# Cross-attention block on eight cores: one pool of PSUM banks, one fixed order, raw queries in the last blocks

### Which function is being tuned?

```python
# sequence length 64, D = 128, 16 heads of 64
def layer0(q, k, v, ...):
    qn, kn, vn = _ln(q, ...), _ln(k, ...), _ln(v, ...)
    attn = einsum('bhte,bhse->bhts', qn@Wq, kn@Wk) + rel_bias[idx]
    p = softmax(attn / sqrt(64))
    x = q + (p @ (vn@Wv)) @ fc_w.T + fc_b
    h = _ln(x, ln2_g, ln2_b)
    return x + gelu(h @ W1.T + b1) @ W2.T + b2
def layer1(X, F):          # X = context, F = output of layer 0
    nX, nF = _layernorm(X), _layernorm(F)
    h = gelu(attention(nF, nX, nX) @ fc1_w.T + fc1_b)       # hidden width 4
    cross = h @ fc2_w.T + fc2_b
    nc = _layernorm(cross)
    return nF + gamma2 * (cross + gamma1 * attention(nc, nc, nc))
y = layer1(ctx_1024, layer0(x, ctx_1024, ctx_1024, ...))
```

### What was edited?

The two kernels differ almost everywhere in form, as all waits are now stated by the bank that an operation reads. What is computed stays the same. The parts:

- Eight PSUM banks form one pool. A table gives each product its bank and its turn in that bank, and each product waits until the previous content of the bank was read. ScalarE and VectorE both evict keys, values and transposed probabilities, by lists.
- The four programs (TensorE, ScalarE, VectorE, GpSimd) have a new order throughout. Adding epsilon, scaling, normalising and shifting are moved between engines in it. The activation tables are loaded by explicit calls.
- The products of head weights use the 64 rows of each head, without zero halves. The value bias is carried in the normalised values, so the branch of sums and products that added it to the output bias is gone. Loads are fewer and in another order.
- The up projection is one plain float32 product instead of three passes.
- In units 3 and 4 the cross scores are taken from untransformed `x1`, with centred keys, and are scaled and shifted afterwards.
- Small products of 4 or 5 rows are padded with zeros to 128. Self exponentials are taken over all partitions and transposed by halves of the identity.
- The first dummy products use a tile of zeros instead of the identity, and are 9 instead of 8.

```diff
-WARM = 8
-VALUES_ON_DVE = {0, 1, 6, 8, 9, 15, 16, 18, 19, 23, 24, 27, 28, 29, 31}
+NBANK = 8
+RAW = (3, 4)
+WARM = 9
+KEYS_AT = [(7, 0), (1, 1), (0, 1), (4, 1), (2, 1), (3, 1), (1, 2), (0, 2), (7, 2), (6, 2), (7, 3), (0, 4), (6, 3),
...
+KEYS_ON_ACT = [0, 1, 2, 3, 5, 7, 6, 8, 9, 13, 17, 18, 19, 20, 23, 24, 25]
+KEYS_ON_DVE = [4, 10, 11, 12, 14, 15, 16, 21, 22, 26, 27, 29, 30, 31, 28]
...
-        ps_s = psum("ps_s", [P, 512])
-        ps_k = psum("ps_k", [P, 2, 512])
-        ps_v = psum("ps_v", [P, 512])
-        ps_t = psum("ps_t", [P, 512])
-        ps_b = psum("ps_b", [P, 512])
-        ps_l = psum("ps_l", [P, 2, 512])
+        bank = [ctx.enter_context(nc.psum_tensor(f"bank{b}", [P, 512], F32)) for b in range(NBANK)]
...
+        def to_read(engine, place):
+
+            b, before = place
+            engine.wait_ge(filled[b], before + 1)
+            return bank[b]
...
             load_xc(0)
...
+            load_kq(0)
+            sp.dma_start(cols[:], cols_in).then_inc(cols_loaded, 16)
+            load_kq(1)
             load_xc(1)
-            sp.dma_start(fcT_s, heads_vf[1]).then_inc(fcT_loaded, 16)
-            sp.dma_start(rows[:], rows_in).then_inc(rows_loaded, 16)
+            sp.dma_start(vf_s, heads_vf.rearrange("a p h d -> p a h d")).then_inc(vf_loaded, 16)
+            load_xc(2)
+            sp.dma_start(rows[:], rows_in[:, 0:R_VB]).then_inc(rows_loaded, 16)
+            load_xc(3)
             sp.dma_start(ffn[:], ffn_in).then_inc(ffn_loaded, 16)
-            load_xc(2)
-            load_xc(3)
...
+            def place(at, freed):
+
+                b, _ = at
+                if freed:
+                    pe.wait_ge(*freed)
+                return bank[b], filled[b]
...
+                for hp in range(HP // 2):
+                    for par in range(2):
+                        b, _ = M_AT[q][par]
+                        last = mm(bank[b][:, hp * D:(hp + 1) * D], half(kq_s, par)[:, q, 0, hp, :], half(kq_s, par)[:, q, 1, hp, :],
+                                  start=True, stop=True)
...
-                    mm(up_bank(u, k), w1_lo[:, k, :], ht_hi[:, all_tokens(u)], start=True, stop=False)
-                    mm(up_bank(u, k), w1_hi[:, k, :], ht_lo[:, all_tokens(u)], start=False, stop=False)
-                    mm(up_bank(u, k), w1_hi[:, k, :], ht_hi[:, all_tokens(u)], start=False, stop=True).then_inc(f_mm, 1)
...
+                for k in range(2):
+                    last = mm(to[:, k * n * P:(k + 1) * n * P], w1t[:, 2 * i + k, :], ht[:, all_tokens(u)], start=True, stop=True)
...
+                    pe.wait_ge(f_steps[u], 1 if u in RAW else 2 * n + 4 + j)
+                    last = transpose(to[:, j * P:(j + 1) * P], (x1 if u in RAW else fq)[:, UNITS[u][0] + j, :], ident[:])
...
+                for j, t in enumerate(range(UNITS[u][0], tiles_through(u))):
+                    activation(small_exp[:, t], bank[b][:, j * SEQ:(j + 1) * SEQ], ACT.Exp, bias=neg_max[:, 1, t:t + 1])\
+                        .then_inc(self_steps[u], 1)
...
+            warm_up(); prep_m(0, None, None); transpose_ctx(0, None); prep_m(1, None, None); project_ctx(0, None)
+            transpose_x(0, None); keep_warm(3, KEYS_AT[0], None); keys(0, 0, None); keys(0, 1, m_out(0, 1))
+            keys(0, 2, m_out(0, 0)); keys(0, 3, m_out(1, 1)); keys(0, 4, ctx_out(0)); transpose_ctx(1, k_out(0))
+            keys(0, 5, m_out(1, 0)); keys(0, 6, k_out(1)); project_ctx(1, xf_out(0)); transpose_x(1, x_out(0))
+            keys(0, 7, k_out(2)); prep_v(1, k_out(3), k_out(4)); prep_v(0, k_out(5), xf_out(1))
+            keys(1, 0, ctx_out(1)); transpose_x(2, k_out(7)); keys(1, 1, x_out(1)); transpose_x(3, k_out(6))
...
+            keys(1, 5, k_out(10)); keys(1, 6, k_out(11)); keys(1, 7, k_out(12)); transpose_ctx(2, k_out(13))
+            scores(2, 0, width_out()); scores(0, 0, k_out(14)); scores(1, 0, k_out(15)); scores(1, 1, w_out(0, 1))
+            scores(0, 1, w_out(1, 1)); scores(2, 1, s_out(0)); values(0, w_out(1, 0)); values(1, s_out(2))
```

More of the change, by code:

```diff
@@ L71, in tiles_of @@
+VALUES_ON_DVE = [5, 10, 11, 12, 15, 16, 17, 20, 25, 28, 30, 31]
+PROBS_ON_ACT = [7, 4, 5, 8, 10, 12, 13]
+PROBS_ON_DVE = [2, 0, 1, 3, 6, 11, 9, 14, 15]
+ATTENDED = [1, 0, 3, 2, 4, 5, 6, 7]
+UNIT_OF = [u for u, (_, n) in enumerate(UNITS) for _ in range(n)]
 def tiles_of(u):
@@ L83, in tiles_through, with raw_steps, first_here @@
     return UNITS[u][0] + UNITS[u][1]
[L86 to L94, removed]
+def raw_steps(u):
+    return tiles_of(u) if u in RAW else 0
+def first_here(order, n, per):
+    return not any(m // per == n // per for m in order[:order.index(n)])
 def xattn_kernel(nc, xc, heads_kq, heads_vf, cols_in, rows_in, ffn_in, fc1b_in, fc2_in, out):
@@ L109, in xattn_kernel @@
         ident = sb("ident", [P, P])
+        idle = sb("idle", [P, P])
         cols = sb("cols", [P, NCOL])
-        rows = sb("rows", [P, NROW, D])
+        rows = sb("rows", [P, R_VB, D])
         relb = cols[:, RELB:RELB + SEQ]
@@ L271, in xattn_kernel @@
[L271 to L299, removed]
@@ L312, in xattn_kernel @@
[L312 to L323, removed]
+        k_evac_act, k_evac_dve = sem("k_evac_act"), sem("k_evac_dve")
@@ new lines, in self_probs_out, with ot_out, all_out @@
+        def self_probs_out(u):
+            return act_steps[u], 6
+        def ot_out(u):
+            return out_ready[u], tiles_of(u)
+        def all_out(engine, name_out, numbers):
+            last = {}
+            for s, value in map(name_out, numbers):
+                last[s.name] = (s, max(value, last.get(s.name, (s, 0))[1]))
+            for s, value in last.values():
+                engine.wait_ge(s, value)
+        def to_read(engine, place):
+            b, before = place
+            engine.wait_ge(filled[b], before + 1)
+            return bank[b]
@@ new lines, in prep_v @@
+            def prep_v(q, *freed):
+                pe.wait_ge(vf_loaded, 16)
+                for par in range(2):
+                    if freed[par]:
+                        pe.wait_ge(*freed[par])
+                for k in range(HP // 2):
+                    for par in range(2):
+                        b, _ = W_AT[q][par]
+                        hp = q * HP // 2 + k
+                        last = mm(bank[b][:, k * D:(k + 1) * D], half(vf_s, par)[:, 0, hp, :], half(vf_s, par)[:, 1, hp, :],
+                                  start=True, stop=True)
+                        if k == HP // 2 - 1:
+                            last.then_inc(filled[b], 1)
@@ L643, in attend @@
+            def attend(t, freed):
+                to, done = place(ATTEND_AT[t], freed)
+                all_out(pe, v_out, range(4 * t, 4 * t + 4))
+                all_out(pe, p_out, range(2 * t, 2 * t + 2))
                 for hp in range(HP):
                     for par in range(2):
-                        last = mm(half(ps_b, par)[:, 0:D], probT[:, t % 2, hp, par * SEQ:(par + 1) * SEQ],
+                        last = mm(half(to, par)[:, 0:D], probT[:, t % 2, hp, par * SEQ:(par + 1) * SEQ],
@@ L685, in ffn_down, with transpose_h, ffn_up @@
-            def ffn_down(u):
+                last.then_inc(done, 1)
+            def transpose_h(u, freed):
+                n = tiles_of(u)
+                to, done = place(HT_AT[u], freed)
+                for j in range(n):
+                    pe.wait_ge(h_steps[u], 2 * n + 3 + j)
+                    last = transpose(to[:, j * P:(j + 1) * P], nh[:, UNITS[u][0] + j, :], ident[:])
+                last.then_inc(done, 1)
+            def ffn_up(u, i, freed):
+                n = tiles_of(u)
+                to, done = place(UP_AT[2 * u + i], freed)
+                if u == 0 and i == 0:
+                    pe.wait_ge(ffn_loaded, 16)
+                if i == 0:
+                    pe.wait_ge(act_steps[u], 1)
+                for k in range(2):
+                    last = mm(to[:, k * n * P:(k + 1) * n * P], w1t[:, 2 * i + k, :], ht[:, all_tokens(u)], start=True, stop=True)
+                last.then_inc(done, 1)
@@ new lines, in ffn_down, with ffn_down_part @@
+            def ffn_down(u, freed):
+                to, done = place(DOWN_AT[u], freed)
+                pe.wait_ge(gelu_done[u], FC)
+                for j in range(NJ):
+                    for k in range(FC):
+                        last = mm(to[:, j * D:(j + 1) * D], hid[:, UNITS[u][0] + j, k, :], w2t[:, k, :],
+                                  start=(k == 0), stop=(k == FC - 1))
+                last.then_inc(done, 1)
+            def ffn_down_part(u, ks, freed=None):
+                to, done = place(DOWN_AT[u], freed)
+                for k in ks:
+                    pe.wait_ge(gelu_done[u], k + 1)
+                    last = mm(to[:, 0:D], hid[:, UNITS[u][0], k, :], w2t[:, k, :], start=(k == 0), stop=(k == FC - 1))
+                if k == FC - 1:
+                    last.then_inc(done, 1)
@@ L696, in ffn_down @@
-                last.then_inc(ff_mm, 1)
-            def transpose_f(u):
```

(82 more changed lines are left out.)

1362 lines of the change are left out of this document (697 added, 665 removed).

### Where does the old version spend its time?

How to read it: one execution, slowest core, us unless ns; L and a number is a source line. 1 busy time by engine, 2 the same in 40 slices (tenths; PEclk the granted TensorE clock), 3 DMA queues, 4 the chain that set the end, 5 groups by cost and what they waited for, 6 DMA issues and landing times.

```text
span 166.2 us, 3942 instructions; the slowest of 8 cores (161.4 to 166.2 us)
## 1 busy us (share of the span) xinstructions
PE 148.2 (89%) x1173; PEld 107.5 (65%) x1173; DVE 121.1 (73%) x310; ACT 105.0 (63%) x206; POOL 57.8 (35%) x76
## 2 busy tenths in 40 slices
PE   5596486999999896999999999999699999999982
PEld 5475475984564466665755763796477888867761
DVE  4624398878998998769965726899948366887673
ACT  5355157575688705727746765784586778797890
POOL 4400058130308382286022154003601413774560
PEclk9999999699999999999999999999999999999999
DMA  5999900000000000000000000000000000001002
GB/s 104 210 207 239 370 35 0 6 0 0 0 4 0 2 6 0 0 0 4 0 0 6 0 2 0 4 0 0 4 0 4 0 2 6 0 0 34 4 21 74
DMA packets 4869, 5.59 MB, mean 34 GB/s; under 512 B 493, under 2 KB 3570, under 8 KB 4850
## 3 DMA queue, kind: packets, MB, share of 16 engines
q1 hardware_dynamic: 4850, 5.36, 12.5%
HBM read 4.83 MB, written 0.52 MB: 32 GB/s over the span
## 4 chain that ended last, share of the span: by engine, by line
PE 59%; DVE 14%; issue 11%; DMA 7%; SPq 4%; ACT 3%; DVEq 1%; POOL 0%; ACTq 0%; POOLq 0%
PE ps_v L602 11%; PE ps_s L619 9%; DMA xcs<-in_xc 7%; PE ps_b L645 5%; PE ps_k L581 5%; PE ps_t L632 4%; PE ps_k L583 4%; PE ps_k L582 4%; PE ps_b L504 2%; PE ps_k L694 2%; ACT pbd L909 2%; SPq L469 1%; DVE b_mx L1087 1%; PE ps_l L694 1%; DVE b_sum L1091 1%
## 5 line engine op out<-in xcount | busy, mean ns | idle before, releaser
L850 ACT ACTIVATE kbuf<-ps_k 128x512 f32<-128x512 f32 x32 | 19.1, 601 | 17.4 <-PE ps_k L583 16.2
L581 PE MATMUL ps_k<-kn_hi,m_lo 128*128 128x256 f32 x64 | 21.5, 336 | 0.1
L583 PE MATMUL ps_k<-kn_hi,m_hi 128*128 128x256 f32 x64 | 18.5, 289 | 0.0
L582 PE MATMUL ps_k<-kn_lo,m_hi 128*128 128x256 f32 x64 | 18.5, 288 | 0.0
L619 PE MATMUL ps_s<-kbuf,qn 128*64 128x512 f32 x64 | 17.0, 609 | 0.8 <-DVE prob L1080 0.8
L581 PEld LDWEIGHTS ps_k<-kn_hi,m_lo 128*128 128x128 f32 x64 | 12.6, 197 | 7.5 <-issue 7.2
L860 ACT ACTIVATE vbuf<-ps_v 128x512 f32<-128x512 f32 x17 | 10.2, 599 | 9.2 <-PE ps_v L602 9.0
L645 PEld LDWEIGHTS ps_b<-vbuf,probT 128*64 128x64 f32 x256 | 14.4, 137 | 2.0 <-issue 1.1
L645 PE MATMUL ps_b<-vbuf,probT 128*64 128x128 f32 x256 | 15.4, 273 | 0.0
L1258 POOL TENSOR_TENSOR z_rs<-z_rs,neg_half 128x2 f32<-128x2 f32 x8 | 5.6, 708 | 27.6 <-DVE z_rs L1027 27.6
L1080 DVE TENSOR_TENSOR prob<-ps_s,cols 128x512 f32<-128x512 f32 x16 | 11.0, 689 | 5.2 <-PE ps_s L619 5.0
(11 more groups left out here) (262 smaller groups left out, 365.6 us busy)
## 6 DMA issues: line engine op xcount, KB each, us to landing
xcs<-in_xc SPq DMA_DIRECT2D x4, 256.0 KB, 12.6
vbuf<-in_heads_vf SPq DMA_DIRECT2D x2, 512.0 KB, 11.2
rows<-in_rows SPq DMA_DIRECT2D x1, 576.0 KB, 13.2
kbuf<-in_heads_kq SPq DMA_DIRECT2D x2, 256.0 KB, 4.2
kbuf<-in_heads_kq SPq DMA_DIRECT2D x4, 128.0 KB, 4.7
vbuf<-in_heads_vf SPq DMA_DIRECT2D x2, 256.0 KB, 9.9
ffn<-in_ffn SPq DMA_DIRECT2D x1, 512.0 KB, 13.8
out<-hid SPq DMA_DIRECT2D x3, 128.0 KB, 2.2
```

Of the source, the lines that this page charges most:

```text
L581: mm(dst, m_lo[:, hp, par, :], kn_hi[:, g, :], start=True, stop=False)
L582: mm(dst, m_hi[:, hp, par, :], kn_lo[:, g, :], start=False, stop=False)
L583: last = mm(dst, m_hi[:, hp, par, :], kn_hi[:, g, :], start=False, stop=True)
L850: activation(kbuf[:, g % 2, 2 * hp:2 * hp + 2, :], ps_k[:, n % 2, :].rearrange("p (a t) -> p a t", a=2), ACT.Copy).then_inc(k_evac, 1)
```

### How fast was the old version?

| what | us |
|---|---|
| median of 3 runs (167.09 to 169.0) | 168.75 |
| span of the profiled execution, slowest core (cores: 161.4 to 166.2) | 166.2 |
| TensorE busy | 148.2 (89%) |
| VectorE busy | 121.1 (73%) |
| ScalarE busy | 105.0 (63%) |
| GpSimd busy | 57.8 (35%) |

### Did it help?

Run time went down by 13.7%.

| | before | after |
|---|---|---|
| median of 4 runs, us | 168.88 (167.09 to 169.76) | 145.19 (144.34 to 145.55) |
| span of the profiled execution, slowest core (all cores) | 166.2 (161.4 to 166.2) | 143.3 (138.2 to 143.3) |
| TensorE busy | 148.2 (89%) | 133.5 (93%) |

The ratio is 0.8628, with a 95% interval of 0.856 to 0.8695. The kernel is 13.7% faster, about 23.7 us.

What follows compares the result with a forecast made beforehand. TensorE was taken to bound the middle, almost always busy from 30 to 140 us, but not the ends. Sum: 168.75 - 5 - 1 (head) + 0.5 - 0.5 (middle) - 2.5 (tail) = 160.3 us, range 154 to 168 us.

Steps and rivals of the forecast that it cites:

- the term for the middle: First value or score product to last `attend`: separate banks remove few stalls, 0.5 us; two added centring products cost 0.5 us.
- The head: Opening: earlier loads, shared key evictions and group 1's keys filling the weight wait give 5 us; dropped zero halves, 1 us.
- The up projection: Middle: one plain product (288 ns a record, two records) replaces three reduced passes (373, 280 and 280 ns); about even.
- The tail: After the last attention: raw-query transposes shorten the chain, fuller self exponentials save 0.6 us on each of two steps; 2.5 us.
- The rival: Group 1's keys before first values and scores delay softmax; TensorE stalls in the middle, about 171 us; slower by over 2%: 0.10.

### Why was the prediction wrong?

I predicted 160.3 us, with a range of 154 to 168. The kernel took 145.2. The direction was right, and the size of the gain was 23.7 us where I gave 8.5.

**The main cause of the outcome** is the new order of all engines, which puts TensorE's products of one kind in long runs and keeps it fed. With the eight-bank pool, the new loads and the changed arithmetic, but the old order of the engines, the kernel took 165.4 us; with the new order 145.2. So 20.2 us come with the order, which includes how ScalarE and VectorE share the evictions of PSUM, and only 3.1 us with all the rest taken alone. (The sum misses the 23.7 us by 0.4, because the kernel before was timed again beside that run.)

**The step that failed** is the term for the middle, the stretch between the first value or score product and the end of the last `attend`. I wrote that separate banks should remove few stalls, "since hardly any are there", and gave that 0.5 us. I read this from TensorE's busy share, and gave the order itself no gain. The middle fell by 16.3 us, from 97.7 to 81.4. The products themselves, at full rate, account for 3.0 of this, mostly because five calls of `keys` (3.5 us) moved ahead of it; the unused time fell from 16.5 to 3.2 us. In the kernel before, TensorE was shown 93.5 us busy in those 97.7, but its products need 81.2. A product's record lasts longer than the distance to the next start, so a turnaround of 0.1 us vanishes in it: a pass of `keys` is shown as 0.28 us, and the next one starts after 0.12. The distances of starts would have shown them.

**What the hidden time was.** Products that use half of the array's columns (values, scores, `attend`) and products that use the whole array (keys, transposes, feed-forward) alternated: 69 changes in the middle before, 11 after. At every change 0.09 to 0.10 us is missing between the starts. With a small full-array product put into each of the 32 value products, which makes 75 changes, the new kernel took 159.0 us; with the same zeros as half-column products 148.5. The excess of the middle per added change was 0.106 us. This price takes the full-array product itself at 0.22 us; read straight from the starts, a change is 0.09 to 0.10 us. So 58 fewer changes are worth about 6 us here. In the old order, with moves of one to four places on TensorE alone that halve the changes from 71 to 35, the kernel went from 165.4 to 160.5 us. This is the part of the 13.3 us of unused time that a run isolates. In the middle before there were also six larger gaps that show as idle, 4.2 us in all, the longest ahead of the transposes of normalised activations (1.4 us) and of normalised queries (1.3 us), both on VectorE, and ahead of scores (0.8 us); after shows 0.2 us. About 3 us of the 13.3 are not assigned. The time between 160.5 us (old order, grouped) and 145.2 us (new order) was not separated by a run: 24 more changes of form would be 2.3 us of it, 3.4 us stand in the tail, and how the rest divides between the other engines' orders, the shared evictions and the clock stays open.

**The banks.** In the old order the eight banks brought little, as I said: pool, loads and arithmetic together gave 3.1 us, and the middle became no shorter (99.4 to 101.0 us). What the pool gives by itself wasn't run. But the banks aren't idle either. The new order with six banks instead of eight took 152.5 us, 7.3 more, with TensorE waiting 3.0 us for evictions of keys ahead of `keys`, where it waits 0.2 us with eight. The order needs the banks; I judged the two parts as if their gains were separate sums. Sharing the evictions between ScalarE and VectorE is part of this. The Trainium skill advises, in "TensorEngine Tiling (Array Packing)", section Performance Considerations, under PSUM Bottleneck, to use both engines for emptying PSUM. No run here shows that alone.

**The head**, up to the first value or score product. I expected 6 us: less idle time, because loads come earlier and group 1's keys fill the wait, and cheaper products of head weights. Idle time in the first 30 us did fall, by 5.6 us, from 9.6 to 4.0. The stretch to the first value or score product became only 3.7 us shorter on the slowest core, but it now holds five more calls of `keys`, 3.5 us of work. So the work done by then came about 7 us earlier, and this term holds. The kernel with the old order of the engines says the same: its head, with no more calls of `keys` than before, was 26.0 to 30.2 us over the cores, against 30.9 to 35.8. With the loads put back in the old order the new kernel took 148.2 us, 3.0 more. The products of the query and key head weights were busy for 2.3 us instead of 4.3, on cores that ran at full pace in them.

The low clock made heads longer in both kernels, so it can't be said to have taken some of the gain back: the fastest core's head went from 30.9 to 27.0 us, the slowest core's from 35.8 to 32.1. In the kernel before, four records of the head products took 2.05 us on the slowest core and 1.10 on the fastest. On the slowest core of the new kernel the granted clock was 0.58 between 10 and 20 us, and the passes of `keys` stood 0.21 us apart until 18 us. On the fastest (core 0) they stood 0.12 us apart from the first one on, and the head was 27.0 us instead of 32.1. The clock column can miss this. These are the rows of core 1 and then of core 0 for 10 to 20 us, with TensorE's busy time and records first and the clock third from the end:

```profile
10.00:20.00 10.00, 9.63 (x63) 9.44 (x64) 7.14 (x30) 6.61 (x15) 3.82 (x7) 1.00 0.72 235
```

```profile
10.00:20.00 10.00, 9.75 (x98) 9.46 (x99) 9.21 (x41) 9.51 (x21) 7.23 (x11) 1.00 0.68 211
```

Both read 1.00, but core 1 did 63 records where core 0 did 98. Its passes of `keys` stood 0.21 us apart until 17 us, and its span was 143.2 us, against 138.2.

**The up projection.** I called one plain product instead of three passes about even. I had compared shown lengths, by which the plain product would even be cheaper (two records of 288 ns against 373, 280 and 280 ns). By the starts a plain product over 256 columns takes 0.43 us, the three passes 0.35. With twelve such products it costs about 1 us, hidden in the larger gain.

**The tail**, behind the last `attend`. I gave it 2.5 us for raw queries and fuller self exponentials. It fell by 2.9 us, from 32.7 to 29.8, but the size came out right by luck as far as the runs show. The kernel with both of these and the old order of the engines had a tail of 33.6 us, 0.9 longer than before. The tail became shorter only with the new order, by 3.8 us, in which the dummy products in it also fell from 8.6 to 3.6 us busy. Whether the two changes help within the new order wasn't tried.

**The rival** that I named, that one fixed order with all of group 1's keys ahead of the first scores starves TensorE in the middle and ends at 171 us, was wrong in its direction. The same order is the source of the gain: after the sixteen calls of `keys`, six of `scores` and sixteen of `values` follow at full rate, 0.215 us a pair of value products, while softmax runs on the other engines, and TensorE shows 81.2 us busy in 81.4.

### What carries over to other kernels?

On an engine whose ends are modelled, don't take "busy" for "full": count the work by the distance of starts in an undisturbed run of equals, and compare it with the length of the stretch. Products that use the array in the same form belong in runs, because a change costs the same 0.1 us whether one product follows or sixteen. An order and the buffers that it needs are one change: judge them together, since neither alone (3.1 us from all but the order, and 7.3 us lost from two banks fewer) tells what they bring.

### What did the runs show of the hardware?

- A change between half-column (128*64) and full-array (128*128) products takes TensorE 0.09 to 0.11 us, in both directions, and no row counts it as idle. Between kinds of product of one form it takes 0.00 us, with float16 values beside float32 scores too.
- A wait on a semaphore that is already met costs TensorE nothing: value pairs stand 0.215 us apart with a wait between every third pair.
- A product over only four columns (float32) adds about 0.22 us in the full form, worked out from the 0.11 us between the starts of such records in the new kernel, but a pair of half-column products over the same zeros adds 0.09 us, measured by the distance of the calls.
- In the old order with the new arithmetic, one wait of 1.85 us was followed by the lower level of the clock, 1.2 GHz, for some 6.7 us; over ten microseconds the mean was 0.66 on the slowest core, and 0.66 to 0.83 on all. With the products grouped, TensorE was idle on the slowest core for 3.6 of the same ten, and the clock stayed at 1.00 there, while three other cores show 0.66 or 0.67. Which pattern of idleness lowers the clock wasn't tried.
- The granted clock of a row can read 1.00 while products run at the pace of the lower level: on one core of the new kernel, between 15 and 17 us, with the passes of `keys` 0.21 us apart instead of 0.12. The distance of starts shows it.
